# Pooling, setup and attention in one block: the first norm, the weight folds and half of the rotary products become steps of the pooling

## The chip, the cores and the metric

The kernel runs on one NeuronCore of one Trainium2 chip. The metric is the device time of one execution in microseconds (us). Lower is better.

## What is computed

The input x has 8 batches of 8192 positions with 128 channels, all in float32.

```
# 1. pooling: softmax over each chunk of 16 positions, per channel
logits = einsum("bncd,ed->bnce", x.reshape(8, 512, 16, 128), W) + b
h = sum(xr * softmax(logits, axis=-2), axis=-2)            # 8 x 512 x 128
# 2. attention: y = layernorm(h); u, v, z = conv_module(y) with 256, 256, 128 channels
#    conv_module: silu((layernorm(y) * ln_g + ln_b) @ w + b), then h + 3-tap convolution
qk4 = z[..., None, :] * gamma + beta                       # four heads, each rotated:
rotary(t) = t * cos + swap_pairs(t) * sin
#    quadratic attention in groups of 64, a linear part, a gate, an output conv_module
h = h + attention(layernorm(h))
# 3. feed-forward: 2 shared experts and the top 6 of 64 routed experts per token
h = h + ffn(layernorm(h))
```

For each head the rotary of z * gamma + beta is a part that depends on z and a part rot = beta * cos + beta_swapped * sin that depends on parameters alone. LayerNorm scales and shifts are folded into the projection weights (w, ow) and into biases (pb) once per run.

## The kernel before

The program is a chain of blocks. A block ends when all engines have come to its end, and the next one starts after that.

1. **Constants.** SyncE (SP) loads the pooling matrix tok_wT and the parameter table par, GpSimd (POOL) makes the identity.
2. **Pooling** (pool_chunks, L52). The 65536 positions are 128 units of 512. SP loads four units at a time (1 MB) into two x_in buffers. All engines walk the same turns u = 0, 1, 2, ...; in turn u an engine does a few steps, each for an older unit (the lags stand in each call of pipeline, for DVE in L270). TensorE (PE) transposes unit u (L154), subtracts the maximum of unit u - 3 in PSUM for three units of four (L170) and projects unit u - 1 (L162). ScalarE (ACT) copies the transposed unit u (L180), adds the bias to the maximum of unit u - 2 (L187) and takes the exponential of unit u - 4 (L200). POOL multiplies unit u - 4 by its weights (L208) and adds halves of the exponentials for three units of four (L213); every fourth turn it writes the pooled columns to hT (L222). VectorE (DVE) does the two sums of unit u - 6 (L256, L259), the maximum of unit u - 1 (L233), the subtraction for the fourth unit of four (L241) and every fourth turn a reciprocal (L268). Turns 0 to 15 are written out, turns 16 to 127 are a loop, the last seven are written out again.
3. **Setup** (in attend_and_route, L584 on). POOL clears and fills small tables (L592 to L611), PE makes the biases from ln_b (L619, L622), DVE scales w, ow and a few parameters (L630 to L643).
4. **Attention and routing, experts, combination**, one block. POOL first makes the tables of the planner (L324 to L333). For each of 8 batches of 512 tokens there are stages with steps: 1 is the first norm (a: transpose and statistics, n: normalise, r: residual, c: transpose back; m: the products rot, for batch 0 alone), 2 the projections, convolutions and rotary products, 3 the attention, 4 the second norm and the router, 5 the scatter to the experts. The table STEPS gives each step a due time and START each batch a start; SEQUENCE is all steps of all batches sorted by these, and every engine walks its own steps in that order. An engine never skips: a step that waits holds all later steps of its engine. In the pooling too, each engine is in order.

For batch 0 of attention the order on DVE is: statistics of batch 0 (s1a), normalise (s1n), residual terms (s1r), rot (s1m), statistics of batch 1, convolution of z (s2a, L1086 and L1089), normalise batch 1, convolution of u, residual terms of batch 1, then the swap of z (s2z, L1096), then the rotary steps (s2r). The inverse square roots of each norm are made on POOL (L1003). s2r is the first step that reads rot:

```python
            dve.wait_ge(z_cos, b + 1)
            dve.wait_ge(rot_made, 4)
```

## Time and profile before

| | us |
|---|---|
| median of 3 runs | 1014.79 |
| lowest, highest | 1012.50, 1015.12 |
| the profiled execution, its own time | 1014.75 |
| its span, first to last instruction | 1012.9 |
| busy PE, DVE, POOL, ACT | 821.2, 708.1, 690.7, 541.5 |
| mean granted TensorE clock | 0.926 |

The time of an execution is its span and about 1.9 us around it. Busy shares over the whole span mix stages with different limits, so the sections below are read by stage: the start (0 to 20 us), the pooling (to 270 us), the setup block (to 276 us), the attention (to about 600 us), the experts and the combination. In a row of the timeline the first number is the start, the second the length; "x4" merges four instructions; in brackets stands how long the engine had been idle and what ended the idle time. A group of waits gives us in total, how many, and the longest.

### The profile page before, as it was taken

The numbers are of one execution on the slowest core, as the hardware profiler recorded it, in microseconds if no ns is written. First come the engines' busy times: TensorE is split into PE (matmuls) and PEld (weight loads), VectorE is DVE, ScalarE is ACT, GpSimd is POOL, SyncE is SP. The second block draws the span as 40 slices with busy tenths as digits, with TensorE's granted clock in tenths as the row PEclk, the third lists the DMA queues.
The fourth block names the chain that finished last, engine by engine and source line by source line (L and its number), as shares of the span: only waits on it lengthen the run. The fifth ranks groups of instructions, "written<-read, shape, count | busy, mean of one in ns | idle before, by whom it ended". The sixth has DMA issues, their size and how long they took to land. (4 is left out here: it accounts for less than half of the span.)

```text
span 1012.9 us, 17472 instructions
## 1 busy us (share of the span) xinstructions
PE 821.2 (81%) x3870; PEld 555.4 (55%) x3870; DVE 708.1 (70%) x2020; ACT 541.5 (53%) x1170; POOL 690.7 (68%) x734
## 2 busy tenths in 40 slices
PE   6999999999558788889879866238888887788738
PEld 3555555555234454546545534137777776666637
DVE  2999999999798879888898554614444444444448
ACT  3777777777256666766756542013333333333348
POOL 2999999999711127777777777727777777777720
PEclk9999999999769899999999888669999999998969
DMA  5443344333080001111111159124444444444269
GB/s 185 146 144 124 127 149 138 124 128 120 0 182 1 0 9 47 45 44 44 43 45 44 52 201 399 57 66 106 109 110 110 110 108 110 109 110 109 76 258 342
DMA packets 82458, 112.30 MB, mean 111 GB/s; under 512 B 12368, under 2 KB 53712, under 8 KB 81360
## 3 DMA queue, kind: packets, MB, share of 16 engines
q1 hardware_dynamic: 63952, 80.69, 25.3%
q0 software_dynamic: 13312, 28.47, 8.4%
q10 hardware_dynamic: 5120, 2.30, 1.2%
q8 instruction: 29, 0.48, 0.2%
q14 instruction: 45, 0.37, 0.1%
HBM read 76.28 MB, written 35.13 MB: 110 GB/s over the span
## 5 line engine op out<-in xcount | busy, mean ns | idle before, releaser
L1341 POOL DMA_INDIRECT ys<-wide,e_dest x224 | 214.5, 958 | 88.9 <-issue 57.0
L1027 POOL DMA_INDIRECT xs<-scatter_rows,r_slot_int x192 | 197.7, 1030 | 70.0 <-issue 52.7
L208 POOL TENSOR_TENSOR x_weighted<-x_T,x_exp 128x512 f32<-128x512 f32 x128 | 163.1, 1274 | 29.4 <-ACT x_exp L200 29.4
L162 PE MATMUL ps_logit<-x_T,tok_wT_sb 128*128 128x512 f32 x256 | 132.5, 600 | 0.0
L1370 PE MATMUL ps_out<-arena,wide 128*128 x384 | 104.1, 414 | 29.7 <-ACT half_x_hi L1406 20.7
L1414 ACT ACTIVATE wide<-ps_out 128x256 f32<-128x256 f32 x112 | 42.8, 383 | 130.2 <-PE ps_out L1370 104.9
L154 PEld LDWEIGHTS ps_xT<-ident,x_in 128*128 128x128 f32 x512 | 65.0, 143 | 77.0 <-issue 76.0
L180 ACT ACTIVATE x_T<-ps_xT 128x512 f32<-128x512 f32 x128 | 76.4, 597 | 54.4 <-PE ps_xT L154 54.4
L1370 PEld LDWEIGHTS ps_out<-arena,wide 128*128 128x128 f32 x384 | 72.9, 202 | 51.6 <-issue 43.1
L170 PE MATMUL ps_logit<-x_max_bias,x_minus 128*128 128x512 f32 x192 | 98.6, 595 | 0.9 <-ACT x_max_bias L187 0.9
L233 DVE TENSOR_REDUCE x_max<-ps_logit 128x32 f32<-128x512 f32 x128 | 87.5, 684 | 15.1 <-PE ps_logit L162 15.0
L1003 POOL TENSOR_TENSOR ln_rstd<-ln_var,minus_half 128x4 f32<-128x4 f32 x32 | 36.0, 1129 | 84.8 <-DVE ln_var L1045 84.4
L1434 DVE TENSOR_TENSOR wide<-wide,ps_out 128x256 f32<-128x256 f32 x112 | 45.5, 420 | 68.7 <-ACT wide L1414 67.3
L259 DVE TENSOR_REDUCE x_wsum<-x_weighted 128x32 f32<-128x512 f32 x128 | 86.3, 674 | 0.0
L154 PE MATMUL ps_xT<-ident,x_in 128*128 128x128 f32 x512 | 78.0, 276 | 9.5 <-DMA x_in<-in_x 9.5
L162 PEld LDWEIGHTS ps_logit<-x_T,tok_wT_sb 128*128 128x128 f32 x256 | 46.4, 192 | 45.8 <-issue 42.2
L213 POOL TENSOR_TENSOR x_exp_halves<-x_exp 128x256 f32<-128x256 f32 x96 | 70.1, 730 | 0.0
L200 ACT ACTIVATE x_exp<-ps_logit,par 128x512 f32<-128x512 f32 x96 | 64.8, 676 | 0.0
L1422 ACT ACTIVATE wide<-ps_ln_out 128x512 f32<-128x512 f32 x56 | 33.4, 597 | 48.0 <-PE ps_ln_out L1390 22.9
L1463 DVE TENSOR_TENSOR e_dest<-e_place,e_off 128x4 int32<-128x4 f32 x56 | 9.2, 164 | 67.2 <-DMA ys<-wide,e_dest 67.1
L1393 PEld LDWEIGHTS ps_ln_out<-arena,wide 128*128 128x128 f32 x384 | 51.8, 192 | 4.0 <-issue 1.1
L1393 PE MATMUL ps_ln_out<-arena,wide 128*128 x384 | 52.0, 275 | 0.9 <-DVE wide L1469 0.9
(252 smaller groups left out, 1804.5 us busy)
## 6 DMA issues: line engine op xcount, KB each, us to landing
x_in<-in_x SPq DMA_DIRECT2D x32, 1024.0 KB, 5.3
e_rows<-xs SPq DMA_DIRECT2D x192, 70.0 KB
arena<-ys SPq DMA_DIRECT2D x16, 768.0 KB, 15.1
...
arena<-in_down SPq DMA_DIRECT2D x4, 1024.0 KB
ys<-wide,e_dest POOLq DMA_INDIRECT x224
...
```

The source lines that it names most:

```text
L154: mm = nc.tensor.transpose(psX[v % 2][:, a * P:(a + 1) * P], xin[:, n, k, a * D:(a + 1) * D], ident[:, :])
L162: nc.tensor.matmul(psL[v % R][:, :], wT[:, :], xT[:, v, :], start=True, stop=True)\
L170: nc.tensor.matmul(psL[v % R][:, :].rearrange("d (g c) -> d g c", g=GU), minus[:, :], mb[:, v % R, :].unsqueeze(2).to_broadcast([P, GU, CH ...
L180: nc.scalar.activation(xT[:, v, :].rearrange("d (g a q) -> d a g q", g=GU, a=A), psX[v % 2][:, :].rearrange("d (a g q) -> d a g q", a=A, g ...
L208: nc.gpsimd.tensor_tensor(xe[:, v % R, :], xT[:, v, :], ex[:, v % R, :], ALU.mult)\
L213: nc.gpsimd.tensor_tensor(eh[:, v % R], e3[:, :, 0:CHUNK // 2], e3[:, :, CHUNK // 2:], ALU.add)\
L233: nc.vector.tensor_reduce(mx[:, v % 2, :], psL[v % R][:, :].rearrange("d (g c) -> d g c", g=GU), AX.X, ALU.max).then_inc(maxed, 1)
L259: nc.vector.tensor_reduce(wsum[:, n, k, :], src, AX.X, ALU.add).then_inc(wsummed, 1)
L1027: nc.gpsimd.indirect_dma_start(out=xs, out_offset=bass.IndirectOffsetOnAxis(ap=sli[:, q, k:k + 1], axis=0), in_=rows[:, q, k // K, :], in_ ...
L1341: pool.indirect_dma_start(out=ys, out_offset=bass.IndirectOffsetOnAxis(ap=dest[:, q, n:n + 1], axis=0), in_=yb[:, q, n, :], in_offset=None ...
L1370: mm = nc.tensor.matmul(out, xT[:, q, t * P:(t + 1) * P], gu[:, bass.ds(es[t] * (2 * F), 2 * F)], start=True, stop=True)
L1393: mm = nc.tensor.matmul(out, hTt[:, q, t * P:(t + 1) * P], down[:, bass.ds(es[t] * D, D)], start=True, stop=True)
```

## The change

- The pooling has no block of its own. It hands its steps to the block of the attention, which each engine runs first. The setup block and the block of the constants are gone too. Waits that took the place of the block ends stand where something is first needed (pooled, consts, folded, cleared, w_loaded, copied, weighted, esummed).
- The pooling's buffers are parts of the attention's: x_in lies in q4, x_T and the halves in tok, the exponentials and products in the five wide buffers, the small tables in gT; its PSUM banks are ps_out and ps_ring.
- SP loads unit 0 alone first, then tok_wT and par, then units 1 to 3 one by one, w and ow, the second 1 MB, and the rest.
- Steps that stood in the setup block or at the head of the attention are now called between two turns of the pooling, by a table for each engine: FOLD is turn 4, EARLY is turn 121. PE makes the biases after turn 4, ACT (not DVE) folds w and ow after turn 5, DVE adds the biases after turn 6. The products for rot are made on ACT, two for each head, after turns 8, 10, 12 and 14; POOL adds the two halves of each in s1a of batch 1; s2z of batch 0 waits for them. Stage 1 of batch 0 runs after turns 121 (PE), 122 (DVE), 123 (POOL), 124 (DVE), 125 and 127 (ACT), 126 (PE).
- POOL clears its tables and fills the planner's before the pooling. The last eight turns of the loop are written out, so that steps can stand between them.

```diff
@@ pooling: functions for each engine instead of a block of its own @@
-def pool_chunks(nc, mem, sem, x_dram, later, later_loaded):
+def pool_chunks(nc, mem, sem, x_dram, w_d, ow_d, later, later_loaded, buffers, banks, pooled):
...
-        xin = sb("x_in", [P, 2, UNITS, A * D])
-        xT = sb("x_T", [P, 2 * R, 512])
+    xin = buffers["xin"].rearrange("p (n u k) -> p n u k", n=2, u=UNITS)
+    xT = buffers["xT"].rearrange("p (v k) -> p v k", v=2 * R)
...
-        block = ctx.enter_context(nc.Block())
...
+        def written_out(begin, end):
+            for u in range(begin, end):
+                turn(u, u % (2 * UNITS))
+                for step in between.get(u, ()):
+                    step()
+        written_out(0, 4 * UNITS)
-            with eng.Fori(2, NSUPER // 2) as i:
+        with eng.Fori(2, NSUPER // 2 - 1) as i:
...
-            for u in range(LAST + 1, LAST + 1 + lag):
-                turn(u, u % (2 * UNITS))
+        written_out(LAST + 1 - 2 * UNITS, LAST + 1 + lag)
@@ SyncE @@
-            for n in range(2):
-                sp.dma_start(xin[:, n], x_v[n]).then_inc(loaded[n], 16)
-            for dst, src in later:
-                sp.dma_start(dst[:], src).then_inc(later_loaded, 16)
+        sp.dma_start(xin[:, 0, 0], x_v[0, :, 0]).then_inc(first_loaded[0], 16)
+        sp.dma_start(mem["tok_wT"][:, :], later["tok_wT"]).then_inc(consts, 16)
+        sp.dma_start(mem["par"][:, :], later["par"]).then_inc(consts, 16)
+        for k in range(1, UNITS):
+            sp.dma_start(xin[:, 0, k], x_v[0, :, k]).then_inc(first_loaded[k], 16)
+        sp.dma_start(mem["w"][:, :], w_d).then_inc(raw_loaded, 16)
+        sp.dma_start(mem["ow"][:, :, :], ow_d).then_inc(raw_loaded, 16)
+        sp.dma_start(xin[:, 1], x_v[1]).then_inc(loaded[1], 16)
+        for dst, src in later["rest"]:
+            sp.dma_start(dst[:], src).then_inc(later_loaded, 16)
@@ batch_pipeline: stage 1 of batch 0 is left to the pooling @@
-        if fn is not None:
+        if fn is not None and (b, stage) != (0, 1):
...
+FOLD, EARLY = 4, LAST - 6
@@ attend_and_route: the setup block (POOL's memsets, PE's ps_bias, DVE's scales) is gone @@
-    with ExitStack() as setup:
-        psB = setup.enter_context(nc.psum_tensor("ps_bias", [P, 512], F32))
-        block = setup.enter_context(nc.Block())
...
+    stage0 = pooling(
+        dict(xin=q4[:, :, :, :].rearrange("p q i t -> p (q i t)"),
+             xT=tok[:, :, :, :, :].rearrange("p q j c e -> p (q j c e)")[:, 0:8 * T],
+             eh=tok[:, :, :, :, :].rearrange("p q j c e -> p (q j c e)")[:, 8 * T:10 * T],
+             ex=mem["wide"][0:2], xe=mem["wide"][2:4], rest=mem["wide"][4],
+             small=gT[:, :, :].rearrange("p f t -> p (f t)")),
+        [bank(n) for n in range(4)] + [t[:, :] for t in ring], pooled)
@@ TensorE @@
+        def projection_biases():
+            pe.wait_ge(stage0["raw_loaded"], 32)
+            for c in range(5):
+                nc.tensor.matmul(psR[:, c:c + 1], w[:, c * P:(c + 1) * P], pc("ln_b", c // 2),
+                                 start=True, stop=True)
+            for f in range(2):
+                mm = nc.tensor.matmul(psR[:, 5:6], ow[:, f, :], pc("out_lb", f), start=(f == 0), stop=(f == 1))
+            mm.then_inc(bias_mm, 1)
...
         def s1a(b, q):
+            pe.wait_ge(pooled, UNITS_OF_BATCH * (b + 1))
...
+        stage0["pe"](pe, {FOLD: (projection_biases,), EARLY: (lambda: s1a(0, 0),), EARLY + 5: (lambda: s1c(0, 0),)})
@@ ScalarE @@
+        def fold():
+            act.wait_ge(bias_mm, 1)
+            for c in range(5):
+                nc.scalar.activation(w[:, c * P:(c + 1) * P], w[:, c * P:(c + 1) * P], ACT.Copy,
+                                     scale=pc("ln_g", c // 2)).then_inc(folded, 1)
+            for f in range(2):
+                nc.scalar.activation(ow[:, f, :], ow[:, f, :], ACT.Copy, scale=pc("out_g", f)).then_inc(folded, 1)
+
+        def rotation_half(i):
+            def step():
+                act.wait_ge(w_loaded, 16 * 5)
+                act.wait_ge(halved, 4)
+                nc.scalar.activation(rot[:, i, :], cos[:, :], ACT.Copy, scale=pc("beta", i)).then_inc(rot_half, 1)
+                nc.scalar.activation(cv[:, 1, i, :], sin[:, :], ACT.Copy, scale=pc("beta_sw", i))                  .then_inc(rot_half, 1)
+            return step
...
+        stage0["act"](act, {FOLD + 1: (fold,), **{FOLD + 4 + 2 * i: (rotation_half(i),) for i in range(4)},
+                            EARLY + 4: (lambda: s1r(0, 0),), EARLY + 6: (lambda: s1c(0, 0),)})
@@ GpSimd @@
             inverse_root(0, b, var_eps[0], rstd_r, TJ)
+            if b == 1:
+                add_rotation_halves()
...
+        def add_rotation_halves():
+            for i in range(4):
+                pool.wait_ge(rot_half, 2 * i + 2)
+                nc.gpsimd.tensor_tensor(rot[:, i, :], rot[:, i, :], cv[:, 1, i, :], ALU.add).then_inc(rot_made, 1)
+
+        stage0["pool_first"](pool)
+        clear()
         plan_pool(pool)
+        stage0["pool"](pool, {EARLY + 2: (lambda: s1a(0, 0),)})
@@ VectorE @@
-        def s1m(b, q):
-            if b:
-                return
-            for i in range(4):
-                nc.vector.tensor_scalar(rot[:, i, :], cos[:, :], pc("beta", i), None, ALU.mult)\
-                  .then_inc(rot_half, 1)
-            for i in range(4):
-                dve.wait_ge(rot_half, i + 1)
-                nc.vector.scalar_tensor_tensor(out=rot[:, i, :], in0=sin[:, :], scalar=pc("beta_sw", i),
-                                               in1=rot[:, i, :], op0=ALU.mult, op1=ALU.add).then_inc(rot_made, 1)
...
         def s2z(b, q):
             dve.wait_ge(conv, b * 5 + 1)
+            if b == 0:
+                dve.wait_ge(w_loaded, 16 * 5)
+                dve.wait_ge(rot_made, 4)
...
+        scale_parameters()
+        stage0["dve"](dve, {FOLD + 2: (add_biases,), EARLY + 1: (lambda: s1a(0, 0),),
+                            EARLY + 3: (lambda: s1n(0, 0), lambda: s1r(0, 0))})
```

**ScalarE, turns 5 to 8 of the pooling.** Before (x_T is the copy, x_max_bias the bias, x_exp the exponential):

```order
L180 ACTIVATE x_T<-ps_xT 128x4x32x4
L187 ACTIVATE x_max_bias<-x_max,par 128x32
L200 ACTIVATE x_exp<-x_shift,par 128x512
L180 ACTIVATE x_T<-ps_xT 128x4x32x4
L187 ACTIVATE x_max_bias<-x_max,par 128x32
L200 ACTIVATE x_exp<-ps_logit,par 128x512
L180 ACTIVATE x_T<-ps_xT 128x4x32x4
L187 ACTIVATE x_max_bias<-x_max,par 128x32
L200 ACTIVATE x_exp<-ps_logit,par 128x512
```

With the change, turn 5, the fold and turn 6, and then turn 8 with its rotary products (arena<-ps_ring is the copy, gated_norm_T the bias, wide the exponential):

```order
L191 ACTIVATE arena<-ps_ring 128x4x32x4
L198 ACTIVATE gated_norm_T<-gated_norm_T,par 128x32
L211 ACTIVATE wide<-wide,par 128x512
L868 ACTIVATE proj_w_sb<-proj_w_sb,par 128x128 x5
L871 ACTIVATE out_w_sb<-out_w_sb,par 128x128 x2
L191 ACTIVATE arena<-ps_ring 128x4x32x4
L198 ACTIVATE gated_norm_T<-gated_norm_T,par 128x32
L211 ACTIVATE wide<-ps_out,par 128x512
```

```order
L191 ACTIVATE arena<-ps_ring 128x4x32x4
L198 ACTIVATE gated_norm_T<-gated_norm_T,par 128x32
L211 ACTIVATE wide<-ps_out,par 128x512
L877 ACTIVATE arena<-cos_sb,par 128x512
L878 ACTIVATE arena<-sin_sb,par 128x512
L191 ACTIVATE arena<-ps_ring 128x4x32x4
L198 ACTIVATE gated_norm_T<-gated_norm_T,par 128x32
L211 ACTIVATE wide<-wide,par 128x512
```

Seven small activations stand between turns 5 and 6, and two of 512 columns behind turn 8 (and 10, 12, 14).

**VectorE, end of the pooling and head of the attention.** Before, from the entry to the attention's block (the first five kinds are the norm of batch 0, arena<-cos_sb and arena<-sin_sb are rot, the last row is batch 1):

```order
L584 UNCONDITIONAL_BRANCH
L1641 UNCONDITIONAL_BRANCH
L1038 BN_STATS ln_stats<-ps_ln_in 128x6 x4
L1041 BN_AGGR ln_mv<-ln_stats 128x2 x4
L1044 TENSOR_SCALAR ln_var<-ln_mv 128x4
L1045 TENSOR_SCALAR ln_var<-ln_mv 128x4
L1062 TENSOR_SCALAR h_norm_tok<-ps_ln_in,ln_mv,ln_rstd 128x128 x4
L1048 SCALAR_TENSOR_TENSOR ln_shift<-ln_mv,ln_rstd 128x4
L1070 TENSOR_SCALAR ln_one_more<-ln_rstd 128x4
L1076 TENSOR_SCALAR arena<-cos_sb,par 128x512 x4
L1080 SCALAR_TENSOR_TENSOR arena<-sin_sb,par,arena 128x512 x4
L1038 BN_STATS ln_stats<-ps_ln_in 128x6 x4
```

With the change, from the last reciprocal of the pooling (L1087 to L1094 are the statistics of batch 1, L1141 and L1144 the convolutions, L1126 the normalising of batch 1):

```order
L282 RECIPROCAL gated_norm_T<-gated_norm_T 128x128
L1087 BN_STATS ln_stats<-ps_ln_in 128x6 x4
L1090 BN_AGGR ln_mv<-ln_stats 128x2 x4
L1093 TENSOR_SCALAR ln_var<-ln_mv 128x4
L1094 TENSOR_SCALAR ln_var<-ln_mv 128x4
L1141 SCALAR_TENSOR_TENSOR arena<-arena,par 128x512
L1144 SCALAR_TENSOR_TENSOR arena<-arena,par 128x512
L1126 TENSOR_SCALAR h_norm_tok<-ps_ln_in,ln_mv,ln_rstd 128x128 x4
L1141 SCALAR_TENSOR_TENSOR arena<-arena,par 128x512
L1144 SCALAR_TENSOR_TENSOR arena<-arena,par 128x512
L1097 SCALAR_TENSOR_TENSOR ln_shift<-ln_mv,ln_rstd 128x4
L1134 TENSOR_SCALAR ln_one_more<-ln_rstd 128x4
```

The norm of batch 0 and rot are gone from here; behind the last reciprocal comes batch 1 at once.

**GpSimd, end of the pooling with the change** (hT are the pooled columns, ln_rstd the inverse roots of batch 1, arena<-arena the four additions for rot):

```order
L238 TENSOR_TENSOR hT<-gated_norm_T 128x128
L224 TENSOR_TENSOR wide<-arena,wide 128x512
L238 TENSOR_TENSOR hT<-gated_norm_T 128x128
L1019 TENSOR_TENSOR ln_rstd<-ln_var,minus_half 128x4 x2
L1075 TENSOR_TENSOR arena<-arena 128x512 x4
L1019 TENSOR_TENSOR ln_rstd<-ln_var,minus_half 128x4 x7
```

Before, the memsets of the setup block and of the planner stood between the last hT and the first ln_rstd, and there were no additions.

## Rows read from the trace of the kernel before

**Rows 1.** Busy time by stretch: width, then each engine's us, clock, DMA, GB/s.
```profile
20.00:60.00 40.00, 40.00 (x155) 21.52 (x154) 37.94 (x69) 29.56 (x63) 37.72 (x41) 1.00 0.41 140
...
277.00:300.00 23.00, 10.94 (x26) 4.99 (x24) 20.17 (x57) 12.42 (x21) 4.64 (x9) 0.65 0.91 201
300.00:340.00 40.00, 31.96 (x119) 20.24 (x120) 31.21 (x75) 24.42 (x43) 5.44 (x5) 0.85 0.00 0
```

**Rows 2.** Waits of DVE and of ACT inside the pooling, 24 to 256 us.
```profile
DVE x_max L233 <- PE ps_logit L162: 1.1, 2, 0.5
```
```profile
ACT x_T L180 <- PE ps_xT L154: 43.1, 90, 0.9
ACT x_max_bias L187 <- DVE x_max L233: 7.5, 29, 0.3
ACT x_exp L200 <- DVE x_shift L241: 7.2, 30, 0.3
```

**Rows 3.** Timeline of the last block change: the norm of batch 0 and what follows.
```profile
268.82 0.95 DVE L268 RECIPROCAL x_rec<-x_esum 128x128 f32<-128x128 f32 x1
...
279.38 2.04 POOL L1003 TENSOR_TENSOR ln_rstd<-ln_var,minus_half 128x4 f32<-128x4 f32 x2 [1.75 <-DVE ln_var L1045]
280.46 1.37 DVE L1062 TENSOR_SCALAR h_norm_tok<-ps_ln_in,ln_mv,ln_rstd 128x128 f32<-128x128 f32 x4 [1.16 <-POOL ln_rstd L1003]
...
281.81 0.17 DVE L1070 TENSOR_SCALAR ln_one_more<-ln_rstd 128x4 f32<-128x4 f32 x1
...
283.47 2.73 DVE L1080 SCALAR_TENSOR_TENSOR arena<-sin_sb,par,arena 128x512 f32<-128x512 f32 x4
...
286.12 0.89 DVE L1038 BATCH_NORM_STATS2 ln_stats<-ps_ln_in 128x6 f32<-128x128 f32 x4
...
288.06 0.75 DVE L1086 SCALAR_TENSOR_TENSOR arena<-arena,par 128x512 f32<-128x512 f32 x1 [0.50 <-ACT arena L892]
...
292.40 0.71 DVE L1096 STREAM_SHUFFLE arena<-arena 128x512 f32<-128x512 f32 x1
```

**Rows 4.** Timeline of the start: loads, PE's first transposes, POOL's first product.
```profile
1.26 0.42 SPq L1584 DMA_DIRECT2D par<-in_par  x1
...
9.50 1.94 PE L154 MATMUL ps_xT<-ident,x_in 128*128 128x128 f32 x8 [9.50 <-DMA x_in<-in_x]
...
19.78 1.27 POOL L208 TENSOR_TENSOR x_weighted<-x_T,x_exp 128x512 f32<-128x512 f32 x1 [18.25 <-ACT x_exp L200]
```

**Rows 5.** Loads issued in the first 20 us: count, KB each, us to landing.
```profile
x_in<-in_x SPq DMA_DIRECT2D x3, 1024.0 KB, 5.5
...
par<-in_par SPq DMA_DIRECT2D x1, 28.5 KB, 2.2
```

**Rows 6.** Costliest groups by shape, 60 to 250 us of the pooling.
```profile
L162 PE MATMUL ps_logit<-x_T,tok_wT_sb 128*128 128x512 f32 x196 | 100.3, 593 | 0.0
...
L180 ACT ACTIVATE x_T<-ps_xT 128x512 f32<-128x512 f32 x98 | 58.5, 597 | 34.7 <-PE ps_xT L154 34.7
```

**Rows 7.** Timeline: the bias products of the setup block on PE.
```profile
270.89 2.27 PE L619 MATMUL ps_bias<-par,proj_w_sb 128*128 128x1 f32 x10 [8.19 <-PEq L63]
...
273.02 0.99 PE L622 MATMUL ps_bias<-par,out_w_sb 128*128 128x1 f32 x4
```

**Rows 8.** Timeline: ScalarE pieces with a scale and a bias, 282 to 288 us.
```profile
282.01 1.50 ACT L880 ACTIVATE hT<-ps_ln_in,ln_shift,ln_one_more 128x128 f32<-128x128 f32 x4 [18.40 <-DVE ln_one_more L1070]
...
287.22 0.81 ACT L892 ACTIVATE arena<-arena,par,conv_mid 128x512 f32<-128x512 f32 x1
```

**Rows 9.** Timeline: one turn of the pooling on PE and ACT, and DVE's tail.
```profile
254.66 1.02 PE L170 MATMUL ps_logit<-x_max_bias,x_minus 128*128 128x512 f32 x2
...
255.75 0.32 ACT L187 ACTIVATE x_max_bias<-x_max,par 128x32 f32<-128x32 f32 x1 [0.30 <-DVE x_max L233]
...
256.81 1.02 PE L170 MATMUL ps_logit<-x_max_bias,x_minus 128*128 128x512 f32 x2
...
266.41 0.42 DVE L256 TENSOR_REDUCE x_esum<-x_exp_halves 128x32 f32<-128x256 f32 x1 [0.88 <-POOL x_exp_halves L213]
```

484 lines of the change are left out of this document (242 added, 242 removed).

## Prediction

> **What bounds the kernel now.** I read the busy time by stretch first, then the waits inside the pooling, then the timeline where one block ends and the next begins. The reader is to see three things. In the pooling PE is busy all of a 40 us stretch and DVE 37.94 [rows 1]; from 24 to 256 us DVE waits 1.1 us in all [rows 2]. So PE and DVE set the pace there together, and ACT has idle time: it waits 43.1 + 7.5 + 7.2 = 57.8 us [rows 2]. The pace is one unit in 1.94 us (98 units, two records each, in 190 us [rows 6]). At the seam DVE, which carries most of the attention's first batch, finishes the pooling at 268.82 + 0.95 = 269.77 us and starts the swap of z of batch 0 at 292.40 [rows 3]. The seam is 292.40 - 269.77 = 22.6 us. At the start PE does nothing before 9.50 us, when the first x_in has landed [rows 4].
>
> The argument follows that one point, the swap of z on DVE. All later steps are the same instructions in the same order, so I let the rest of the kernel shift with it.
>
> **The start.** Now par is issued behind one quarter of x_in, one issue (0.42 us, and a little) later than the 1.26 us of before [rows 4]; it lands 2.2 us after its issue [rows 5], at 3.9 us. If it queues behind the quarter: 1 MB takes 5.5 us to land and par 2.2 [rows 5], so a megabyte adds 3.3 us and a quarter 0.8, 4.7 us. PE starts between these; I take 4.2, nearer to the small transfer, since the quarter has a head start: **-5.3 us** (bounds -4.4 with unit 1 landing late too, and -5.6). The filling of the pipeline, 19.78 - 9.50 us from PE's start to POOL's first product [rows 4], keeps its length. The tables that POOL now makes first fitted before between the end of the pooling and the first root, 279.38 - 269.77 = 9.6 us [rows 3], waits included. POOL's first product is due at 14.5 us, so they are hidden; if POOL were later than that, each microsecond would count.
>
> **Work put into the early turns.** PE's fourteen bias records took 2.27 + 0.99 = 3.3 us [rows 7] when PE had just been idle for 8.19 us. Amid the pooling it is warm, at best twice as fast: 1.6. PE is a bound there, so all of it is on the path. I take 2.0, near the lower end: **+2.0 us**. ACT gets seven activations of 128 columns and eight of 512. Four of 128 took 1.50 us with a scale and a bias [rows 8], 0.37 each; with one pointer fewer I take 0.30. For 512 columns the rows give 0.60 without pointers [rows 6] and 0.81 with two [rows 8]; I take the middle less the overlap of neighbours, 0.63. That is 7 x 0.30 + 8 x 0.63 = 7.1 us. In turns 6 to 15 ACT has 57.8 us / (232 / 1.94) = 0.48 us of idle a turn, 4.8 in all. And it may be late by what the bias of the maximum is ahead of PE: it ends at 255.75 + 0.32 and PE takes it at 256.81, 0.7 us [rows 9]. What is left is 7.1 - 4.8 - 0.7: **+1.6 us**. Bounds 0 (idle and lead swallow it) and 7.1 (none of the idle is usable). What is late then is the maximum's bias, so PE's subtraction, the projection behind it, and DVE's next maximum with all sums queued behind it.
>
> **Work put into the last turns.** DVE takes the statistics, 288.06 - 0.50 - 286.12 = 1.44 us, and the normalising with the residual terms, 281.81 + 0.17 - 280.46 = 1.52 us [rows 3], both at turns in which it has no idle. That is 3.0 us. Later in the tail DVE waits 0.88 us for POOL's halves [rows 9], and this gap closes: **+2.1 us**. The two inverse roots cost POOL 2.04 us [rows 3] three or four turns before; DVE works through turn 123 and half of 124 before it asks for them, so no wait there. POOL, 2 us later than before, stays behind DVE's 3.0. PE's eight transposes and ACT's residual and copy lie under this delay. If DVE were ahead instead, its wait for the roots would be the next to show, up to 2 us.
>
> DVE so ends the pooling at 269.77 - 5.3 + 2.0 + 1.6 + 2.1, that is **+0.4 us** later than before.
>
> **The seam.** Out of the 22.6 us go the block changes, the setup block, the norm of batch 0, its way to the first activation (a table load among it, now beside DVE's last sums) and rot on DVE, which ends at 283.47 + 2.73 us, right before the statistics of batch 1. What is left on DVE is 286.12 to 292.40 with 0.50 idle [rows 3], 5.8 us. But the swap now waits for rot_made, and POOL makes rot in its step for batch 1: it starts when DVE's statistics are done (1.5 us with the signal), does the two roots (2.04) and four additions of 512 columns. I price an addition at POOL's product of two such tiles, 1.27 us [rows 4]: 1.5 + 2.04 + 5.1 = 8.7 us. So a new wait of 8.7 - 5.8 = 2.9 us appears on DVE, in front of the swap; behind it are queued all rotary steps and the convolutions of u and v, and ACT finds its next activation late by nothing, since it waits for DVE anyway. The seam shrinks from 22.6 to 8.7: **-13.9 us**.
>
> A rule speaks for a longer wait. In the pooling POOL's products run beside DVE's reductions, of one input each, and show no loss; the rows never have them beside a DVE instruction that reads two tiles of SBUF, as the convolution of u does. The Trainium skill (SBUF — State Buffer, "SBUF: two separate sides") says that DVE with two SBUF inputs and GpSimd take a shared port pair as an exclusive lock, the other fully blocked. No row here shows that. By it the seam would be some 1.5 us longer.
>
> **The sum.** +0.4 - 13.9 = -13.5 us. The profiled execution took 1014.75 us with a span of 1012.9, so it would now take 1001.3. The median of the runs shown is 1014.79, the same for this purpose: **1001.3 us**.
>
> **Rivals.**
> 1. The early work is swallowed: PE's and ACT's additions fall into time in which the filling pipeline waits for something else. For it: ACT's 57.8 us of idle, and DVE is not yet saturated in the first turns. Against: PE has no idle time from 20 us on [rows 1], and these steps come just before and after that. 1001.3 - 3.6 = 997.7 us.
> 2. The front gain does not come: the small loads land behind x, or the quarter units come one by one too slowly for PE. For it: one queue, eight issues of 0.42 us [rows 4] up to the second megabyte. Against: 1 MB takes 5.5 us [rows 5]. 1001.3 + 5.3 = 1006.6 us.
> 3. The additions on POOL and DVE's two-input instructions hold each other off: two convolution instructions of 0.75 us [rows 3] fall in that time, so +1.5 us, 1002.8 us. (That is the skill's port rule.)
> 4. **Slower than before**: the pooling does not return to its pace. Maximum, bias, subtraction and projection form a ring through DVE, ACT and PE, with 0.7 us to spare in two turns [rows 9]. If ACT's lateness after the rotary products stays in the ring, every turn lasts as long as one with a subtraction, 256.81 - 254.66 = 2.15 us [rows 9], not 1.94. Over 113 turns that is 23.7 us: 1025.0 us. It decides from 13.5 / 113 = 0.12 us a turn, a pace of 2.06. Against it: ACT regains 0.48 us in each turn, and nothing in the loop changed.
> 5. It is not DVE's start that the attention waits for, and the gain is absorbed later. DVE is busy only 31.21 of 40 us from 300 on [rows 1], with 20.17 of 23 before [rows 1]; these gaps are waits for PE and ACT inside the same batch, which shift along, while nothing with a clock of its own is due: the zeros of xs go out earlier than before. 1014.8 us.
>
> **How the numbers follow.** Forecast 0.51, rival 1 0.15, rival 2 0.10, rival 3 0.16, rival 4 0.04, rival 5 0.04. The first four are all faster by over 0.3% (3.0 us, about what a measurement of this kernel tells from no change): 0.92. Within 0.3%: 0.04; slower: 0.04. For the range I add the bounds: ACT's term up to 5 us more, the start 1 us less, the wait for rot 1.5 us more, against PE and ACT free of charge and a little from the clock, whose granted mean was 0.65 from 277 to 300 us [rows 1] when PE stood idle. That reaches from 996.5 to 1008.0 us and leaves out rivals 4 and 5 and the far ends.
>
> **What would show it.** Right: PE's first transpose near 4.2 us; POOL's first product near 14.5 plus at most 2; DVE's last reciprocal of the pooling ending near 270.2; an idle of about 3 us on DVE before the swap of z, ended by POOL's addition; the swap at 278.9 us; the pace of 1.94 us a unit in the loop. Wrong: a pace above 2.0; DVE idle at the normalising of batch 0, ended by the roots; ACT waiting for par or the table load in the first unit; or a swap at 279 us and yet an end that has not moved by as much, which would make the whole step "the rest shifts along" false.

## The result and the profile after

| | us |
|---|---|
| changed, median of 6 executions | 1001.14 (999.77 to 1006.17) |
| before, median of 6 beside them | 1014.75 |
| ratio to before, 95% interval | 0.9903 (0.988 to 0.9926) |
| the profiled execution, its own time and span | 1001.64, 999.9 |
| the same kernel in a later experiment (e9), median of 6 | 1004.35, ratio 0.9905 (0.9879 to 0.9932) |

The change makes the kernel faster by about 1%. The ratio is the one on record and not the quotient of the two medians above it, which is 0.9866; for e9 the quotient, 1004.35 / 1013.47 = 0.9910, lies by its ratio. So the gain is between 9 and 14 us. The forecast was 1001.3 us, and the profiled execution took 1001.64. That is closer than the working deserves, and part of it is luck: the terms below were off by up to 2.5 us each, and 2.2 us of this execution's gain fell in the stretch behind the seam, which no edit touches. The same kernel measured again has a median 3.2 us higher. Its twelve executions lie in two groups, six from 999.77 to 1001.64 us and six from 1004.22 to 1006.17, with none between.

The start, on PE (timeline of the changed kernel; compare [rows 4]):

```profile
4.15 1.09 PE L162 MATMUL ps_ring<-ident,arena 128*128 128x128 f32 x4 [4.15 <-DMA par<-in_par]
...
6.52 1.12 PE L162 MATMUL ps_ring<-ident,arena 128*128 128x128 f32 x4 [1.28 <-DMA arena<-in_x]
7.43 1.92 PE L170 MATMUL ps_out<-arena,tok_wT_sb 128*128 128x512 f32 x2
9.14 0.75 PE L162 MATMUL ps_ring<-ident,arena 128*128 128x128 f32 x4
9.72 1.02 PE L170 MATMUL ps_out<-arena,tok_wT_sb 128*128 128x512 f32 x2
...
14.06 1.17 PE L682 MATMUL ps_ln_out<-par,proj_w_sb 128*128 128x1 f32 x10
15.09 0.59 PE L685 MATMUL ps_ln_out<-par,out_w_sb 128*128 128x1 f32 x4
```

And on ACT and POOL:

```profile
5.33 1.28 ACT L191 ACT_TABLE_LOAD   x1 [5.33 <-PE ps_ring L162]
...
6.62 0.60 ACT L191 ACTIVATE arena<-ps_ring 128x512 f32<-128x512 f32 x1
...
14.86 1.27 POOL L224 TENSOR_TENSOR wide<-arena,wide 128x512 f32<-128x512 f32 x1 [8.96 <-ACT wide L211]
```

PE starts at 4.15 us, waits 1.28 us for the second quarter of x, and runs its first 512-column product in 1.92 us, the next in 1.02. The bias products take 1.76 us, against the 2.27 + 0.99 of [rows 7].

Ahead of ACT's first copy stands a table load of 1.28 us (ACT_TABLE_LOAD). It starts only when PE's first transposes have ended, and the copy begins at 6.62. In the kernel before, the load was over at 5.11 us, 4.4 us ahead of PE's first transposes at 9.50:

```profile
3.83 1.28 ACT L180 ACT_TABLE_LOAD   x1 [3.83 <-PEq L1577]
...
11.27 2.07 PE L162 MATMUL ps_logit<-x_T,tok_wT_sb 128*128 128x512 f32 x2
```

From PE's first transpose to its first product pass 7.43 - 4.15 = 3.28 us now, 11.27 - 9.50 = 1.77 before.

The last turns of the pooling, on DVE, POOL, ACT and PE (the same timeline):

```profile
248.80 1.27 POOL L224 TENSOR_TENSOR wide<-arena,wide 128x512 f32<-128x512 f32 x1
248.90 0.36 DVE L1090 BATCH_NORM_AGGREGATE ln_mv<-ln_stats 128x2 f32<-128x6 f32 x4
249.30 0.80 DVE L1093 TENSOR_SCALAR ln_var<-ln_mv 128x4 f32<-128x4 f32 x1
250.01 0.15 DVE L1094 TENSOR_SCALAR ln_var<-ln_mv 128x4 f32<-128x4 f32 x1
...
251.71 0.32 ACT L198 ACTIVATE gated_norm_T<-gated_norm_T,par 128x32 f32<-128x32 f32 x1 [1.83 <-DVE gated_norm_T L247]
...
252.18 1.10 PE L180 MATMUL ps_out<-gated_norm_T,wide 128*128 128x512 f32 x2 [1.63 <-ACT gated_norm_T L198]
...
254.62 1.26 POOL L224 TENSOR_TENSOR wide<-arena,wide 128x512 f32<-128x512 f32 x1
254.99 0.92 DVE L1097 SCALAR_TENSOR_TENSOR ln_shift<-ln_mv,ln_rstd 128x4 f32<-128x4 f32 x1
255.83 0.16 DVE L1134 TENSOR_SCALAR ln_one_more<-ln_rstd 128x4 f32<-128x4 f32 x1
```

Two tiny DVE instructions on 128x4 take 0.80 and 0.92 us. Both begin inside a POOL product and end with it: 249.30 + 0.80 = 250.10 against 248.80 + 1.27 = 250.07, and 254.99 + 0.92 = 255.91 against 254.62 + 1.26 = 255.88. Their neighbours of the same size take 0.15 and 0.16. While DVE does this extra work, the bias of the maximum on ACT waits for it, and PE behind ACT.

The seam, from DVE's last reciprocal of the pooling to the swap of z of batch 0 (compare [rows 3]):

```profile
270.86 0.95 DVE L282 RECIPROCAL gated_norm_T<-gated_norm_T 128x128 f32<-128x128 f32 x1
271.73 0.82 DVE L1087 BATCH_NORM_STATS2 ln_stats<-ps_ln_in 128x6 f32<-128x128 f32 x4
...
273.25 2.37 POOL L1019 TENSOR_TENSOR ln_rstd<-ln_var,minus_half 128x4 f32<-128x4 f32 x2 [0.84 <-DVE ln_var L1094]
...
275.59 5.81 POOL L1075 TENSOR_TENSOR arena<-arena 128x512 f32<-128x512 f32 x4
275.96 1.44 DVE L1141 SCALAR_TENSOR_TENSOR arena<-arena,par 128x512 f32<-128x512 f32 x1
277.43 1.63 DVE L1144 SCALAR_TENSOR_TENSOR arena<-arena,par 128x512 f32<-128x512 f32 x1
278.99 1.21 DVE L1097 SCALAR_TENSOR_TENSOR ln_shift<-ln_mv,ln_rstd 128x4 f32<-128x4 f32 x1
...
281.56 0.06 DVE L1153 MEMSET spare<- 1x1 f32 x1 [1.27 <-POOL arena L1075]
...
281.61 0.73 DVE L1154 STREAM_SHUFFLE arena<-arena 128x512 f32<-128x512 f32 x1
```

The reader is to see a chain through POOL: statistics until 273.25, two inverse roots (2.37 us), four additions (5.81), and only then the swap. DVE's convolution pieces, 0.75 us each before [rows 3], take 1.44 and 1.63 beside the additions, and the residual term 1.21 in place of 0.16. DVE still waits 1.27 us at the end (2.9 were forecast), so POOL is what ends last. The seam is 281.61 - 271.81 = 9.80 us, against 22.63 before.

From here on the steps are the same as before. All experiments are read by the same four marks, each in the one profiled execution of its kernel: the start of DVE's first pooling reciprocal (R1), from it to the start of the last (R1 to R32), the seam, and from the swap of z of batch 0 to that of batch 7.

| | R1 | R1 to R32 | seam | swap 0 to 7 | median | ratio (95%) |
|---|---|---|---|---|---|---|
| before | 31.86 | 236.96 | 22.63 | 247.61 | 1014.75 | |
| changed | 28.98 | 241.88 | 9.80 | 245.76 | 1001.14 | 0.9903 (0.988 to 0.9926) |
| e1 no additions | 30.09 | 241.88 | 5.75 | 246.99 | 999.9 | 0.9878 (0.9857 to 0.99) |
| e2 additions in gaps | 30.57 | 241.87 | 5.75 | 247.66 | 998.29 | 0.9852 (0.9831 to 0.9873) |
| e3 first norm late | 30.63 | 237.27 | 17.59 | 247.57 | 1007.63 | 0.9947 (0.9927 to 0.9967) |
| e4 PE and ACT held | 31.68 | 241.87 | 12.63 | 248.13 | 1006.96 | 0.9942 (0.9921 to 0.9962) |
| e5 rot on DVE | 30.33 | 241.55 | 10.15 | 246.79 | 1003.97 | 0.9916 (0.9896 to 0.9936) |
| e6 one big first load | 34.33 | 241.87 | 9.81 | 247.72 | 1007.76 | 0.9949 (0.9931 to 0.9968) |
| e7 ACT's norm later | 29.76 | 241.86 | 9.81 | 246.16 | 1003.81 | 0.9909 (0.9888 to 0.993) |
| e8 no early folds | 28.09 | 241.88 | 9.80 | 247.86 | 1001.87 | 0.9886 (0.9863 to 0.9909) |
| e9 changed again | 31.29 | 241.88 | 9.79 | 247.77 | 1004.35 | 0.9905 (0.9879 to 0.9932) |
| e10 gaps again | 30.16 | 241.88 | 5.74 | 246.74 | 998.56 | 0.987 (0.9841 to 0.9899) |
| e11 gaps, ACT late | 30.40 | 241.86 | 5.75 | 247.67 | 1000.46 | 0.9871 (0.9848 to 0.9895) |
| e12 gaps, early products | 30.26 | 241.87 | 5.75 | 247.52 | 1000.15 | 0.9878 (0.9852 to 0.9905) |

One of e5's six executions took 3864.77 us; it is left out, and its median is that of the other five.

The two middle columns repeat to 0.02 us. The first scatters by 2.3 us between the two profiles of the changed kernel, the fourth by 2.0. The stretch behind the fourth, from the swap of batch 7 to the end, is 472.9 us before and 472.5 and 472.3 in the two profiles of the changed kernel, but 469.2 to 469.7 in e1, e4 and e10 and 475.2 in e7, and nothing in it was edited. A single profile is therefore exact on the inside of the pooling and on the seam, and not on the rest, and neither is a median of six, to 3 us.

One more mark splits the first column: the start of POOL's first product, at 19.78 us before [rows 4], 14.86 in the changed kernel and 17.18 in e9. From it to R1 pass 12.08 us before and 14.11 to 14.13 in every run with the bias products on PE and the rotary products on ACT; in e5, without the latter, 13.85, and in e8, without the former, 12.34. This part repeats too. What scatters is the part ahead of it: from PE's first transpose to POOL's first product it is 10.28 us before and from 10.71 (the changed kernel's first profile) to 12.63 (e6) in the other runs, 12.60 in e9.

### The profile page after: what moved, and what is told of

Its sections match the earlier page's. It is cut to its first block and busy times, and to the rows that moved or that the text cites. A ratio compares the mean times of both kernels' runs of the same rounds, so it can differ in the third digit from the quotient of the medians.

```text
span 999.9 us, 17415 instructions
## 1 busy us (share of the span) xinstructions
PE 818.7 (82%) x3870; PEld 553.0 (55%) x3870; DVE 706.4 (71%) x2005; ACT 547.4 (55%) x1185; POOL 696.6 (70%) x738
## 5 line engine op out<-in xcount | busy, mean ns | idle before, releaser
L224 POOL TENSOR_TENSOR wide<-arena,wide 128x512 f32<-128x512 f32 x128 | 162.6, 1270 | 24.6 <-ACT wide L211 24.6
L170 PE MATMUL ps_out<-arena,tok_wT_sb 128*128 128x512 f32 x256 | 131.9, 597 | 0.0
L162 PEld LDWEIGHTS ps_ring<-ident,arena 128*128 128x128 f32 x512 | 64.5, 143 | 71.3 <-issue 68.8
L180 PE MATMUL ps_out<-gated_norm_T,wide 128*128 128x512 f32 x192 | 99.0, 597 | 3.9 <-ACT gated_norm_T L198 3.9
L191 ACT ACTIVATE arena<-ps_ring 128x512 f32<-128x512 f32 x128 | 76.4, 597 | 46.0 <-PE ps_ring L162 46.0
L247 DVE TENSOR_REDUCE gated_norm_T<-ps_out 128x32 f32<-128x512 f32 x128 | 87.4, 683 | 12.0 <-PE ps_out L170 12.0
L273 DVE TENSOR_REDUCE gated_norm_T<-wide 128x32 f32<-128x512 f32 x128 | 86.2, 673 | 0.0
L162 PE MATMUL ps_ring<-ident,arena 128*128 128x128 f32 x512 | 78.1, 276 | 5.4 <-DMA par<-in_par 4.2
L229 POOL TENSOR_TENSOR arena<-wide 128x256 f32<-128x256 f32 x96 | 69.6, 725 | 0.0
L211 ACT ACTIVATE wide<-ps_out,par 128x512 f32<-128x512 f32 x96 | 64.9, 677 | 0.0
L719 PE MATMUL ps_ring<-y_T,proj_w_sb 128*128 128x512 f32 x80 | 45.4, 680 | 14.7 <-ACT arena L913 14.7
## 6 DMA issues: line engine op xcount, KB each, us to landing
xs<-p_zeros SPq DMA_DIRECT2D x4, 1120.0 KB, 14.6
```

The lines of the kernel that those rows point to most:

```text
L162: mm = nc.tensor.transpose(psX[v % 2][:, a * P:(a + 1) * P], xin[:, n, k, a * D:(a + 1) * D], ident[:, :])
L170: nc.tensor.matmul(psL[v % R][:, :], wT[:, :], xT[:, v, :], start=True, stop=True)\
L180: nc.tensor.matmul(psL[v % R][:, :].rearrange("d (g c) -> d g c", g=GU), minus[:, :], mb[:, v % R, :].unsqueeze(2).to_broadcast([P, GU, CH ...
L191: nc.scalar.activation(xT[:, v, :].rearrange("d (g a q) -> d a g q", g=GU, a=A), psX[v % 2][:, :].rearrange("d (a g q) -> d a g q", a=A, g ...
L211: nc.scalar.activation(ex[v % R][:, :], src[:, :], ACT.Exp, bias=b_tok).then_inc(exped, 1)
L224: nc.gpsimd.tensor_tensor(xe[v % R][:, :], xT[:, v, :], ex[v % R][:, :], ALU.mult)\
```

## The experiments

**e1. POOL's additions left out.** The two halves of rot are not added (rot holds one half), and DVE waits for the halves alone.

```diff
-            if b == 1:
-                add_rotation_halves()
...
-                dve.wait_ge(rot_made, 4)
+                dve.wait_ge(rot_half, 8)
```

> The changed kernel with POOL's four additions for rot left out (rot then lacks its sine part), and with them VectorE's wait in front of the swap of z. Ledger theory (the seam, 9.8 us from VectorE's last reciprocal to the swap, holds 5.8 us of VectorE's own work and 4.0 us that come from POOL's additions: waiting and instructions held up beside them): the two convolution instructions of u fall back from 1.44 and 1.63 us to 0.75 each, the seam to 5.8, the swap comes at 277.6 us and the time drops by 4.0 us, to 997.1. Rival (the additions are hidden; the long instructions on VectorE have another cause, such as ScalarE or a DMA beside them): the convolutions stay long, the time drops by the pure wait of 1.3 us at most, to 999.8.

The seam is 5.75 us, 4.05 less, the 5.8 that the prediction had for DVE's own work. All of the difference between 9.80 and 5.75 hangs on the additions. The time of 997.1 that was expected isn't reached; the median of 999.9 is even above that of e2, which leaves nothing out.

**e2. The additions in POOL's gaps of the last turns.** Two after turn 125, two after the last turn + 4. Nothing is left out.

```diff
-        stage0["pool"](pool, {EARLY + 2: (lambda: s1a(0, 0),)})
+        stage0["pool"](pool, {EARLY + 2: (lambda: s1a(0, 0),), EARLY + 4: (lambda: add_rotation_halves((0, 1)),),
+                              LAST + 4: (lambda: add_rotation_halves((2, 3)),)})
```

> The changed kernel with the four additions moved: two in POOL's 2.31 us of idle after turn 125, two after its last product, where it waits 1.91 us for the reciprocal. Ledger theory: the additions cost nothing there, since VectorE does one-input reductions then, and the seam shrinks by 4.0 us: swap near 277.8, time 997.2 us. Rival (POOL is needed in the last turns, and two additions of 1.27 us delay its products and so the end of the pooling by 1 to 2.5 us): time 998.5 to 999.7 us.

The timeline of e2 around the first pair:

```profile
257.60 1.50 ACT L885 ACTIVATE hT<-ps_ln_in,ln_shift,ln_one_more 128x128 f32<-128x128 f32 x4 [1.48 <-DVE ln_one_more L1133]
...
258.11 2.49 POOL L1073 TENSOR_TENSOR arena<-arena 128x512 f32<-128x512 f32 x2
...
260.56 1.27 POOL L224 TENSOR_TENSOR wide<-arena,wide 128x512 f32<-128x512 f32 x1
```

The two additions take 1.25 us each and fill the time in which POOL otherwise waited (2.31 us before its next product in the changed kernel). The second pair stands at 271.58 and takes 2.49 us too. R1 to R32 stays at 241.87 and the seam falls to 5.75. This version is faster than both kernels.

**e3. The first norm back behind the pooling,** everything else as changed.

```diff
-        if fn is not None and (b, stage) != (0, 1):
+        if fn is not None:
...
-        stage0["dve"](dve, {FOLD + 2: (add_biases,), EARLY + 1: (lambda: s1a(0, 0),),
-                            EARLY + 3: (lambda: s1n(0, 0), lambda: s1r(0, 0))})
+        stage0["dve"](dve, {FOLD + 2: (add_biases,)})
```

> The changed kernel with the first norm of batch 0 put back behind the pooling, still in the one block; all else as changed. Ledger theory: the pooling ends 4.6 us earlier on VectorE (it paid 4.1 for the norm and 0.4 for the four transposes), near 267.2, and the seam grows from 9.8 to about 14.5 us, the chain of the norm to the first convolution plus VectorE's work behind it, with the additions hidden in it: swap near 281.7, time unchanged within 1 us, 1001. Rival (taking the norm into the pooling is where the change wins): time 4 us or more longer, 1005 or above.

The pooling gets 4.61 us shorter, close to before's (237.27 against 236.96), and the seam 7.79 longer; moving the norm forward earns 3.2 us, and the time is 6.5 above the changed kernel's first median, 4.7 above the median of all its twelve executions (1002.9). The seam's timeline shows what comes back:

```profile
271.30 1.36 DVE L1125 TENSOR_SCALAR h_norm_tok<-ps_ln_in,ln_mv,ln_rstd 128x128 f32<-128x128 f32 x4 [1.16 <-POOL ln_rstd L1018]
...
275.62 0.89 DVE L1086 BATCH_NORM_STATS2 ln_stats<-ps_ln_in 128x6 f32<-128x128 f32 x4 [2.81 <-PE ps_ln_in L695]
...
277.39 1.28 ACT L913 ACT_TABLE_LOAD   x1 [2.55 <-PE ps_ring L719]
...
280.26 0.75 DVE L1140 SCALAR_TENSOR_TENSOR arena<-arena,par 128x512 f32<-128x512 f32 x1 [3.19 <-ACT arena L897]
```

DVE waits for the roots, for PE and for ACT, whose table load (hidden at 266.12 in the changed kernel) is back on the path. The rival is what came; of the theory the earlier end of the pooling held, the seam of 14.5 us and the unchanged time did not.

**e4. PE and ACT may begin the attention only after the pooling's last unit.**

```diff
+        pe.wait_ge(pooled, LAST + 1)
...
+        act.wait_ge(pooled, LAST + 1)
```

> The changed kernel with a meeting point: TensorE and ScalarE wait for the last pooled columns before they go on to batch 1's norm and batch 0's projections, as a block end made them do; the moved work stays in the pooling. Ledger theory: the table load, projection, Silu and middle tap then start at 272.4 instead of 264 to 269, the first convolution comes near 277.5 instead of 273.0, statistics of batch 1 slip by 1 to 2 us too, but the additions on POOL run meanwhile: swap 2 to 4 us later, time 1003 to 1005. Rival (block ends cost by themselves, the overlap behind them is hidden by the wait for rot): time within 1 us of 1001.1.

The seam is 12.63 us, 2.83 longer: ACT loads its table at 278.08 and PE turns batch 1 only at 275.16. PE also comes to it slow: after 7.73 us without work the granted clock is 0.50 from 275.50 to 279.50, and four products (L719) take 3.62 us where the changed kernel's four at 264.99 take 1.88. That PE and ACT run ahead is worth 2.83 us; what else the block end and the setup block cost before, this run doesn't show.

**e5. rot on DVE behind the pooling,** as before, in place of ACT's halves and POOL's additions.

```diff
-        stage0["act"](act, {FOLD + 1: (fold,), **{FOLD + 4 + 2 * i: (rotation_half(i),) for i in range(4)},
+        stage0["act"](act, {FOLD + 1: (fold,),
...
+        s1m(0, 0)
```

> The changed kernel with rot made on VectorE as before, four scalings and four fused multiply-adds at the head of the attention; ScalarE's eight products and POOL's four additions are gone. Ledger theory: the early turns gain nothing (ScalarE's products were swallowed: the pace shift against before stayed at -2.55 us through them), the wait and the hold-ups of 4.0 us go and 4.3 us of VectorE work come in, partly while it would wait anyway: time 1001.1 + 0.3, between 1000.5 and 1002. Rival (my prediction's step: ScalarE's products cost up to 1.6 us in the early turns): time 999.5 to 1000, with the first reciprocals 0.9 us or more earlier.

```profile
272.75 1.77 DVE L1140 TENSOR_SCALAR arena<-cos_sb,par 128x512 f32<-128x512 f32 x4
...
274.44 2.73 DVE L1144 SCALAR_TENSOR_TENSOR arena<-sin_sb,par,arena 128x512 f32<-128x512 f32 x4
...
278.67 2.36 POOL L1019 TENSOR_TENSOR ln_rstd<-ln_var,minus_half 128x4 f32<-128x4 f32 x2 [5.22 <-DVE ln_var L1092]
...
281.37 0.75 DVE L1152 SCALAR_TENSOR_TENSOR arena<-arena,par 128x512 f32<-128x512 f32 x1
282.15 0.75 DVE L1155 SCALAR_TENSOR_TENSOR arena<-arena,par 128x512 f32<-128x512 f32 x1
282.82 0.16 DVE L1095 SCALAR_TENSOR_TENSOR ln_shift<-ln_mv,ln_rstd 128x4 f32<-128x4 f32 x1
```

The same DVE instructions, now with no addition beside them, take 0.75, 0.75 and 0.16. The seam is 10.15 us, DVE's 5.75 and 4.34 for rot. So the whole of the ACT and POOL route, as the change laid it, earned 0.35 us at the seam, and ACT's eight products cost 0.33 behind R1 (241.88 - 241.55) and 0.26 ahead of it (14.11 - 13.85): together it lost about 0.2 us. With the additions in the gaps (e2) it earns 10.15 - 5.75 - 0.59 = 3.8.

**e6. The first megabyte of x in one load again,** behind tok_wT and par.

```diff
-        sp.dma_start(xin[:, 0, 0], x_v[0, :, 0]).then_inc(first_loaded[0], 16)
...
+        sp.dma_start(xin[:, 0], x_v[0]).then_inc(first_loaded[0], 16)
```

> The changed kernel with the first megabyte in one load behind the constants, as before, not a quarter ahead and three behind. Theory that the quarters win the start: TensorE's first transposes at about 7.3 us instead of 4.15, POOL's first product 1.3 us or more later (1.9 us of waiting for later quarters are saved, and TensorE warms up later), loop shift -1.3 instead of -2.55, time 1002.4. Rival (leaving out the block end is all of it, the quarters arrive too late to matter): time within 0.5 us of 1001.1.

PE starts at 7.59 us, R1 is at 34.33, and the rest is unchanged. The quarters are worth 3.4 us at PE's start (7.59 against 4.15) and 2.7 to 5.4 at R1 (against 31.68 and 28.98). I had expected a smaller effect: 1002.4 us, and it is 1007.76.

**e7. ACT's part of the first norm three turns later.**

```diff
-                            EARLY + 4: (lambda: s1r(0, 0),), EARLY + 6: (lambda: s1c(0, 0),)})
+                            EARLY + 9: (lambda: s1r(0, 0), lambda: s1c(0, 0))})
```

> The changed kernel with ScalarE's part of the first norm (residual and copy of y) after turn 130 instead of 125 and 127, so that ScalarE does not wait for VectorE's norm ahead of the copies and biases of later units. Theory (VectorE's own 4.1 us are all that counts in the tail, it is never idle but for 0.9 us): the time stays, 1001.1 within 0.7. Rival (ScalarE's 1.48 us wait and 2.1 us of work there feed back through the ring of maximum, bias, subtraction and projection): the pooling ends 1 us or more earlier, time 1000 or less.

241.86 and 9.81: ACT's 1.50 us of residual did not hold up the tail, as the theory had it; its time, 1001.1 within 0.7, was missed; the profiled execution, 1005.43, spent 475.2 us behind the swap of batch 7, against 472.5. With ACT's own work gone from these turns, ACT and POOL still wait:

```profile
258.57 0.32 ACT L198 ACTIVATE gated_norm_T<-gated_norm_T,par 128x32 f32<-128x32 f32 x1 [2.60 <-DVE gated_norm_T L247]
...
259.54 1.27 POOL L224 TENSOR_TENSOR wide<-arena,wide 128x512 f32<-128x512 f32 x1 [2.20 <-ACT wide L211]
```

So what holds them up is DVE's maximum (L247), late by DVE's own norm. The median, 2.7 above the changed kernel's first, made me ask whether that first median was typical (e9).

**e8. No folds and no bias products in the first turns.** The weights go in without their scales, and ln_b doesn't enter the biases.

```diff
-        stage0["pe"](pe, {FOLD: (projection_biases,), EARLY: (lambda: s1a(0, 0),), EARLY + 5: (lambda: s1c(0, 0),)})
+        stage0["pe"](pe, {EARLY: (lambda: s1a(0, 0),), EARLY + 5: (lambda: s1c(0, 0),)})
```

> The changed kernel with the bias products on TensorE and the folds of the projection weights on ScalarE left out (weights unscaled, biases without ln_b), their waits too. Ledger theory: TensorE's 1.76 us after turn 4 were on the path and ScalarE's 2.2 us of folds mostly not: the pooling's shift against before goes from -2.55 to about -4.3, time 999.4. Rival (both count): shift -6.0, time 997.5. Rival (the filling hides both): shift unchanged, time 1001.

R1 is the earliest of all, 28.09 us, 0.89 before the changed kernel's profile although PE started 0.59 us later (4.74). The clean measure is from POOL's first product to R1: 12.34 us, against 14.11 with both. The difference, 1.77 us, is PE's 1.76; nothing of ACT's folds (2.2 us of work) is left to see. The time of this run is not read, since the later stages get other data.

**e9 to e11. The changed kernel again, the version with gaps again, and both edits of e2 and e7,** side by side on one chip.

> The changed kernel once more, as it is. In the profiled executions so far the first reciprocal of the pooling fell anywhere from 28.0 to 31.7 us with the same start, and everything after moved with it. Theory (the landing of the first loads scatters by 2 to 3 us from one execution to the next, the rest of the kernel doesn't): from the first reciprocal to the last 241.9 us within 0.1, the seam 9.8 us, the time 1001 to 1004 us, above the profiled 1001.6 since its first reciprocal (28.98) was an early one. Rival (1001.1 us is a fixed time of this kernel, and the experiments that came out slower were slower by their edits alone): 1001.1 within 0.7 us.

> The version with POOL's four additions in the gaps of the last turns, beside the changed kernel on the same chip. The changed kernel's seam is 9.80 us, this version's was 5.75: 4.0 us faster than the changed kernel of this call, about 997 to 999.5 us. If the additions' place is worth only what the medians of the earlier runs differ by, 2.8 us or less.

> The additions in the gaps, and ScalarE's normalising of batch 0 three turns later. Alone the later normalising left the end of the pooling where it was (241.86 us from the first reciprocal to the last, against 241.88) and the seam at 9.8. Theory: it does nothing here either, the same time as the version with the gaps within 1 us. Rival: ScalarE's first projections of batch 0 now come later beside an earlier seam, and DVE's convolutions wait for them: up to 3 us slower, shown as idle time on DVE before its first convolution, ended by ScalarE.

e9: inside of the pooling and seam as in the first profile, R1 2.31 us later, swap 0 to 7 2.01 us longer, median 1004.35. That the start scatters held. Its cause as I had put it, the landing of the first loads, did not: PE starts 0.43 us later (4.58), and 12.60 - 10.71 = 1.89 us pass between its first transpose and POOL's first product. The scatter after the seam I had not expected. The twelve executions of the changed kernel run from 999.77 to 1006.17, mean 1002.8; the ten of the version with gaps (e2, e10) have a mean of 998.8. The difference is 4.0 us, with a standard error of 1.1 worked out from these executions (4.5 us for e9 and e10 alone), and the seams differ by 4.05. e11 is within 2 us of e10 at the same R1 to R32 and seam: ACT's later step does nothing that these rows show.

**e12. The version with gaps, and nine transposes of the identity on PE while it waits for par.**

```diff
         pe.wait_ge(ident_made, 1)
+        for i in range(9):
+            nc.tensor.transpose(psX[1][:, 0:P], ident[:, :], ident[:, :])
         pe.wait_ge(consts, 32)
```

> The version with POOL's additions in the gaps, and on PE, from the moment ident is made (1.5 us) until par lands, nine transposes of ident into a bank that is used later. In the profiled executions of the changed start PE's 512-column product took 2.07 to 2.08 us at first and 1.02 later, and the switch came at 9.7 us (the changed kernel) or at 14.2 us (the same kernel again); the first reciprocal of the pooling fell at 28.98 and 31.29. Theory (the scatter of the start is when PE reaches its fast level, and work ahead of the loads brings that forward): products at 1.02 us from 8 us on, the first reciprocal at 28.0 us or before, about 2 us less than the version with gaps: 996.5 us. Rival (the landing of the quarters and the first table load of ScalarE bound the start, PE's level doesn't): the first reciprocal between 28.9 and 31.3 as before, 998.5 us.

```profile
1.58 2.18 PE L154 MATMUL ps_ring<-ident 128*128 128x128 f32 x9 [1.58 <-POOL ident L219]
...
4.46 2.37 PE L164 MATMUL ps_ring<-ident,arena 128*128 128x128 f32 x8 [0.70 <-DMA par<-in_par]
...
7.61 2.08 PE L172 MATMUL ps_out<-arena,tok_wT_sb 128*128 128x512 f32 x2 [0.78 <-ACT arena L193]
...
10.33 1.72 PE L172 MATMUL ps_out<-arena,tok_wT_sb 128*128 128x512 f32 x2
...
12.32 1.02 PE L182 MATMUL ps_out<-gated_norm_T,wide 128*128 128x512 f32 x2
```

A miss: the rival's range for R1, 28.9 to 31.3, is met. The first product after these transposes still takes 2.08 us, R1 is 30.26, and the time is that of the version with gaps within 2 us. Since the fast products did not come sooner, the run doesn't say what they would be worth if they did. It leaves the rival's other half as it is: here too PE waits for ACT's first copy, 0.78 us, behind the table load.

## Why the prediction came out as it did

**The start (-5.3).** PE's start moved by 5.35 us. But R1, which is where the gain must arrive, moved by 2.88 in one profile and 0.57 in the other. The failed step is "the filling of the pipeline keeps its length". From PE's first transpose to POOL's first product it was 10.28 us before, and is 10.71 in the first profile and 12.60 in e9. Two things act on it. One is the way to the first product, 1.77 us before, 3.28 and 3.11 now: in e9 PE waits 1.18 us for ACT's copy behind the table load, in the first profile 1.28 for the second quarter of x while that load runs. The prediction has the table load among its signs of being wrong, and no term for it; no run took it out. The other is how long PE's products stay slow. Before, the first product of 1.02 us came 4.69 us after the first of all (15.96 against 11.27). In the changed kernel it came at 9.72 in the first profile, 2.29 after, which pays for the table load nearly whole. The timeline of e9 has it at 14.22:

```profile
7.69 2.08 PE L170 MATMUL ps_out<-arena,tok_wT_sb 128*128 128x512 f32 x2 [1.18 <-ACT arena L191]
...
10.41 1.92 PE L170 MATMUL ps_out<-arena,tok_wT_sb 128*128 128x512 f32 x2
...
12.97 1.41 PE L180 MATMUL ps_out<-gated_norm_T,wide 128*128 128x512 f32 x2
14.22 1.02 PE L170 MATMUL ps_out<-arena,tok_wT_sb 128*128 128x512 f32 x2
```

That is 6.53 after its first. The later the products reach 1.02, the later R1: 9.72 and 28.98, 14.22 and 31.29, and in e4 14.59 and 31.68, with the other runs of this start and these bias products between. That the slow products are the cause is argued from this order; e12, which was to move them, didn't.

**PE's bias products (+2.0)** cost 1.77 (e8). **ACT's early additions (+1.6)** cost 0.26 + 0.33 = 0.59 for the rotary products (e5) and nothing visible for the folds (e8): the idle time and the lead of the bias swallow most. This is rival 1 for most of ACT's share, not for PE's. Start, PE and ACT together were to give -1.7 by the fourth reciprocal. Against 55.16 before it stands at 52.61 in the first profile and 54.92 in e9, -2.55 and -0.24. The marks add up to both: -5.35 + 0.43 for start and filling, + 2.04 from POOL's first product to R1, + 0.33 behind it; in e9 -4.92 + 2.32 + 2.03 + 0.33.

**The last turns (+2.1)** cost 4.6 (241.88 - 237.27, e3). DVE's work was to be 3.0 us and is 1.92 (248.16 to 250.08) + 2.18 (253.72 to 255.90) = 4.10, since ln_var and ln_shift stand behind POOL's products for 0.65 and 0.76 us more than their neighbours need. PE's four transposes add 0.43 (DVE waits 0.37 us for PE at 246.69). And the gap of 0.88 us behind POOL's halves [rows 9], which was to close, is still there at 268.44 with 0.89. POOL had itself waited 2.31 us for ACT at 258.88, so it was no longer ahead. e7 says where that wait comes from: without ACT's part of the norm it is still 2.20 us, behind a bias that waits 2.60 for DVE's maximum. DVE's lateness goes on through the maximum, ACT and POOL and comes back to DVE's sums, and the gap is 0.90 there. In e3, without the norm, it is 0.88 too: the gap moves with DVE and doesn't take up its delay. I had treated POOL as ahead of DVE by its own work, when it follows DVE's maximum. This was the largest error, 2.5 us.

**The seam (22.6 to 8.7)** became 9.80. The mechanism is the forecast one, DVE waiting for POOL's addition. The sizes: 1.44 us to the roots (1.5 forecast), 2.37 for the roots (2.04), 5.81 for the additions (5.1), 0.2 of signal. In the last turns additions take 1.25 each (e2) and the roots 2.03, beside reductions; so 0.8 us of the 5.81 and 0.3 of the 2.37 go with DVE's convolution pieces beside them. Rival 3 is shown: its 1.5 us measured 1.1. It did not come through DVE, as I had put it, but through POOL, the engine that ends last; the 2.6 us by which DVE's three instructions are longer lie beside POOL's chain and cost nothing of their own. By the Trainium skill (SBUF — State Buffer, "SBUF: two separate sides") DVE and GpSimd exclude each other on their shared port pair where DVE's instruction has two SBUF inputs or runs in a two-port performance mode. The traces agree for the former: 1.44 and 1.63 us with additions beside them, 0.75 without (e5). ln_var reads one SBUF tile and is held up too (0.80 against 0.15), which would be the second condition; that it runs in such a mode no row shows. I had applied the rule to the seam alone and not to the last turns, where the norm's small instructions stand beside POOL's products.

**The rest shifts along.** From swap 0 to swap 7 the first profile gained another 1.85 us, e9 gained nothing (247.77 against 247.61), and the other runs lie between 245.8 and 248.1. Most of the 1.85 lies between the swaps of batch 2 and batch 3: 38.48 us, against 39.95 in e9 and 39.94 before. In the stretch from 340 to 380 us the granted clock (third number from the end) was 1.00 in the first profile and 0.96 in e9. The busy time of that stretch in the changed kernel's first profile:

```profile
340.00:380.00 40.00, 34.01 (x153) 20.02 (x152) 35.28 (x117) 26.51 (x48) 17.58 (x16) 1.00 0.06 21
```

And in e9:

```profile
340.00:380.00 40.00, 34.23 (x148) 20.16 (x147) 33.98 (x111) 26.45 (x50) 14.02 (x13) 0.96 0.05 15
```

Whether the clock is the cause or goes with it isn't settled. The step as such held: no gain was absorbed, and rival 5 is out, like rival 4 (reciprocals in the loop follow each other in 7.77 us for four units, 1.94 a unit, as before). Rival 2 is out in its first half, since the small loads were there at 4.15; of the other half, the quarters coming too slowly, the first profile shows 1.28 us of waiting.

So 1001.64 in the profiled execution is: R1 -2.9, the pooling's inside +4.9, the seam -12.8, the batches -1.85, the rest -0.4, in all -13.0 of span. With e9's marks it is -0.6 + 4.9 - 12.8 + 0.2 - 0.6 = -8.9. Of the first sum, the 2.2 us behind the seam are scatter and none of the prediction's terms; without them this execution would have taken 1003.9. The median of twelve executions is 1002.9, 1.6 us above the forecast, in the empty space between their two groups.
